# Capsule routing on 8 cores: one sequence transfer, a reordered match scale, longer score chunks in four banks, an earlier flag read

## The diff under test

- The host lays the sequence out in the two halves that the kernel wants, and one transfer loads it in place of two.
- Score chunks are 512 columns (five of 512, one of 400, a last one of 165; before six of 448 and one of 437), still seven for a group. Group 1's chunks go round four PSUM banks (the two of before and the two of the logits), group 0's still two.
- The last factor is no longer multiplied into the gain on VectorE: ScalarE scales the capsules by it in a new stage `weigh`, placed behind `attend` in the order, and the match weight goes into a matrix `user_gain` (128 x 32) that takes the place of the constant `user_of` in the matmul for `final`.
- SyncE reads the flag before the stores and branches on it after them.

```diff
--- before.py
+++ after.py
@@ -65,7 +65,9 @@
 MAX_BLOCK = max(BLOCK_TILES)
 PAIR = 2
 
-CHUNK = 448
+CHUNK = 512
+LAST_CHUNK = 165
+SCORE_BANKS = 4
 
 ROWS_UNDER_WAY = 3
 
@@ -77,6 +79,12 @@
 def constant_columns(users):
     groups = users // GROUP_USERS
     return {"ident": P, "same_user": P, "user_of": GROUP_USERS, "minus_own": K, "spread": groups * P, "list_user": users}
+
+
+def score_chunks(quarter):
+
+    starts = [*range(0, quarter - LAST_CHUNK, CHUNK), quarter - LAST_CHUNK]
+    return [(at, end - at) for at, end in zip(starts, [*starts[1:], quarter])]
 
 
 def columns(widths):
@@ -115,13 +123,13 @@
 shares:0.1 log:1.0 back_copy:1.0 length:1.0 one_plus:1.0 denominator:1.0 inverse:1.0 sum:0.2 factor:1.0 project:1.0
 spread_factor:1.0 share_bias:0.2 masked_sum:1.0 capsules:0.2 add_parts:1.0 scale:1.0 peak:1.0 shift:1.0 exp:1.0
 square:0.2 log:0.2 total:1.0 invert:1.0 coefs:1.0 coef_low:1.0 match:0.2 routes:1.0 shares:1.0 length:0.2 sum:1.1
-one_plus:0.2 denominator:0.2 inverse:0.2 factor:0.2 attend:0.2 share_bias:1.1 capsules:1.1 match_sum:0.2 high:1.1
+one_plus:0.2 denominator:0.2 inverse:0.2 factor:0.2 attend:0.2 weigh:0.2 share_bias:1.1 capsules:1.1 match_sum:0.2 high:1.1
 mid:1.1 low:1.1 turn_back:1.1 spread_bias:1.1 square:1.1 log:1.1 back_copy:1.1 length:1.1 one_plus:1.1 least:0.2
 denominator:1.1 inverse:1.1 factor:1.1 project:1.1 spread_factor:1.1 attention:0.2 gain:0.2 add_parts:1.1 scale:1.1
 accumulate:1.1 peak:1.1 shift:1.1 final:0.2 masked_sum:1.1 final_copy:0.2 exp:1.1 total:1.1 invert:1.1 coefs:1.1
 coef_low:1.1 score:0.0 score:0.1 routes:1.1 score_copy:0.0 shares:1.1 score_copy:0.1 sum:1.2 share_bias:1.2
 capsules:1.2 score:0.2 score:0.3 square:1.2 log:1.2 length:1.2 score_copy:0.2 score_copy:0.3 match:1.2 one_plus:1.2
-denominator:1.2 inverse:1.2 factor:1.2 attend:1.2 match_sum:1.2 score:0.4 score:0.5 least:1.2 attention:1.2
+denominator:1.2 inverse:1.2 factor:1.2 attend:1.2 weigh:1.2 match_sum:1.2 score:0.4 score:0.5 least:1.2 attention:1.2
 score_copy:0.4 gain:1.2 final:1.2 score:0.6 final_copy:1.2 score_copy:0.5 score_copy:0.6 score:1.0 score:1.1
 score_copy:1.0 score_copy:1.1 score:1.2 score:1.3 score_copy:1.2 score_copy:1.3 score:1.4 score:1.5 score_copy:1.4
 score_copy:1.5 score:1.6 score_copy:1.6
@@ -135,7 +143,7 @@
 
 
 def capsule_routing(nc, seq_in, table, tableT, params_in, row_params_in, consts_in, out):
-    USERS, SEQ = seq_in.shape
+    USERS, SEQ = seq_in.shape[0] // LIST_PARTS, seq_in.shape[1] * LIST_PARTS
     ITEMS = table.shape[0]
     GROUPS = USERS // GROUP_USERS
     assert GROUPS * GROUP_USERS == USERS and SEQ * COEF_SCALE < 65504
@@ -145,7 +153,7 @@
     assert USERS * LIST_PARTS == P and SEQ % LIST_PARTS == 0 and LIST_SLOTS < SLOTS <= LIST_PARTS * LIST_SLOTS
     PART_SEQ = SEQ // LIST_PARTS
     QUARTER = ITEMS // K
-    CHUNKS = -(-QUARTER // CHUNK)
+    CHUNKS = len(score_chunks(QUARTER))
     ORDER = schedule()
     PAIRS = [[(BLOCK_START[j] + u) // PAIR for u in range(0, BLOCK_TILES[j], PAIR)] for j in range(BLOCKS)]
     GROUP_PAIRS = TILES // PAIR
@@ -238,6 +246,7 @@
         match_in = per_group("match_in", [P, K])
         match_exp = per_group("match_exp", [P, K])
         weighted = per_group("weighted", [P, D])
+        user_gain = per_group("user_gain", [P, GROUP_USERS])
         final = per_group("final", [P, GROUP_USERS])
         outst = per_group("outst", [P, QUARTER])
 
@@ -394,7 +403,7 @@
             return high_half(exact[:, tile, j, :])
 
         def chunk(j):
-            return j * CHUNK, min(CHUNK, QUARTER - j * CHUNK)
+            return score_chunks(QUARTER)[j]
 
         def items_of(j, k):
 
@@ -426,6 +435,21 @@
             engine.wait_ge(flag_ready, 1)
             return engine.If(engine.value_load(flag[0:1, 0:1]) != 0)
 
+        def score_bank(n):
+
+            g, _ = SCORES[n]
+            return score[n % 2] if g < GROUPS - 1 else (score + logits_ps)[n % SCORE_BANKS]
+
+        def copied_before(n):
+
+            g, j = SCORES[n]
+            side = on_vector(g, j)
+            return score_copied[side], sum(on_vector(*SCORES[m]) == side for m in range(n + 1))
+
+        def bank_taken(n):
+
+            return [m for m in range(n) if score_bank(m) is score_bank(n)]
+
         def main_path_over(engine):
 
             engine.wait_ge(stored, 16 * len(SCORES))
@@ -443,9 +467,7 @@
 
         @block.sync
         def _(sp):
-            for part in range(LIST_PARTS):
-                at = SEQ - (part + 1) * PART_SEQ
-                sp.dma_start(seq[part * USERS:(part + 1) * USERS, :], seq_in[:, at:at + PART_SEQ]).then_inc(seq_landed, 16)
+            sp.dma_start(seq[:, :], seq_in).then_inc(seq_landed, 16)
 
             sp.wait_ge(weights_landed, 32)
             wait_rows(sp, GROUPS * TILES)
@@ -453,14 +475,16 @@
                 at, size = chunk(j)
                 here = slice(K * at, K * (at + size))
                 sp.dma_start(tableT_sb[:, here], tableT[:, here]).then_inc(chunk_landed[j], 16)
+            sp.wait_ge(flag_ready, 1)
+            over = sp.value_load(flag[0:1, 0:1])
             for n, (g, j) in enumerate(SCORES):
 
                 at, size = chunk(j)
-                sp.dma_start(out[g, :, at:at + size], outst[g][:, at:at + size])._wait_ge(score_copied[n % 2], n // 2 + 1
+                sp.dma_start(out[g, :, at:at + size], outst[g][:, at:at + size])._wait_ge(*copied_before(n)
                                                                                          ).then_inc(stored, 16)
             main_path_over(sp)
 
-            with overflowed(sp):
+            with sp.If(over != 0):
                 for n in range(GROUPS * CHUNKS):
                     g, j = divmod(n, CHUNKS)
                     at, size = chunk(j)
@@ -509,7 +533,7 @@
         @block.scalar
         def _(act):
             act.add_instruction(mybir.InstLoadActFuncSet(name=nc.get_next_instruction_name(), act_func_set_id=EXP_LN_SET))
-            act.wait_ge(seq_landed, 16 * LIST_PARTS)
+            act.wait_ge(seq_landed, 16)
             act.dma_start(consts[:, :], consts_in).then_inc(consts_landed, 16)
             act.dma_start(params[:, :], params_in).then_inc(weights_landed, 16)
             act.dma_start(row_params[:, :], row_params_in).then_inc(weights_landed, 16)
@@ -572,6 +596,10 @@
                                        )._wait_ge(coef_parts_ready[g], i + 1).then_inc(shares_ready[g], 1)
                 elif stage == "exp":
                     nc.scalar.activation(expd[g][:, :], shifted[g][:, :], ACT.Exp)._wait_ge(shifted_ready[g], i + 1).then_inc(expd_ready[g], 1)
+                elif stage == "weigh":
+
+                    nc.scalar.activation(weighted[g][:, :], caps_ps[g], ACT.Copy, scale=s["factor"]
+                                         )._wait_ge(factor_ready[g], STEPS).then_inc(weighted_ready[g], 1)
                 elif stage == "attention":
 
                     nc.scalar.activation(match_exp[g][:, :], match_ps[g], ACT.Exp, scale=-1.0, bias=s["match_max"],
@@ -584,7 +612,7 @@
                     if not on_vector(g, i):
                         at, size = chunk(i)
                         scored = SCORES.index((g, i))
-                        nc.scalar.copy(outst[g][:, at:at + size], score[scored % 2][:, 0:size])._wait_ge(score_ready, scored + 1).then_inc(score_copied[scored % 2], 1)
+                        nc.scalar.copy(outst[g][:, at:at + size], score_bank(scored)[:, 0:size])._wait_ge(score_ready, scored + 1).then_inc(copied_before(scored)[0], 1)
 
             with overflowed(act):
                 main_path_over(act)
@@ -638,7 +666,7 @@
 
 
 
-            nc.vector.tensor_scalar(wrap[:, :], seq[:, :], 0.0, float(ITEMS), ALU.is_lt, ALU.mult)._wait_ge(seq_landed, 16 * LIST_PARTS).then_inc(wrap_ready, 1)
+            nc.vector.tensor_scalar(wrap[:, :], seq[:, :], 0.0, float(ITEMS), ALU.is_lt, ALU.mult)._wait_ge(seq_landed, 16).then_inc(wrap_ready, 1)
             nc.vector.tensor_scalar(masked[:, :], seq[:, :], 0.0, GONE, ALU.is_equal, ALU.mult).then_inc(masked_marked, 1)
             then(nc.vector.tensor_tensor(item[:, :], seq[:, :], wrap[:, :], ALU.add)._wait_ge(wrap_ready, 1))
             nc.vector.tensor_scalar(is_last[:, :], item[:, :], float(ITEMS - 1), FAR, ALU.is_ge, ALU.mult).then_inc(last_marked, 1)
@@ -775,15 +803,13 @@
                     nc.vector.tensor_reduce(out=s["match_max"], in_=match_ps[g], axis=AX, op=ALU.min)._wait_ge(match_ps_ready[g], 1).then_inc(match_max_ready[g], 1)
                 elif stage == "gain":
                     nc.vector.reciprocal(s["match_inverse"], s["match_total"])._wait_ge(match_expd[g], 2).then_inc(gain_ready[g], 1)
-                    nc.vector.tensor_scalar(s["gain"], s["match_own"], s["match_inverse"], s["factor"], ALU.mult, ALU.mult
+                    nc.vector.tensor_scalar(user_gain[g][:, :], user_of, s["match_own"], s["match_inverse"], ALU.mult, ALU.mult
```

(24 more changed lines are left out.)

## What the kernel has to compute

```python
def squash(s):
    n = jnp.linalg.norm(s, axis=-1, keepdims=True)
    n2 = n * n
    return n2 / (1.0 + n2) * (s / (n + 1e-12))
# N_ITEMS = 12500, HIDDEN = 128, SEQ = 200, K = 4, ITERS = 3, BATCH = 512, all float32
mask = (seq != 0).astype(jnp.float32)
u = emb_table[seq] @ s_w + s_b                      # [b, s, K * HIDDEN]
u = u.reshape(b, s, K, HIDDEN).transpose(0, 2, 1, 3)
capsule_b = jnp.zeros((b, K, s))
for _ in range(ITERS):
    capsule_b = jnp.where(m == 0, -10000.0, capsule_b)
    c = jax.nn.softmax(capsule_b, axis=1)
    v = squash(jnp.einsum('bks,bksd->bkd', c, u))
    capsule_b = capsule_b + jnp.einsum('bksd,bkd->bks', u, v)
att = jnp.einsum('bd,bkd->bk', emb_table[seq[:, -1]], v)
w = jax.nn.softmax(att, axis=-1)
final = jnp.einsum('bk,bkd->bd', w, v)
score = final @ emb_table.T                         # [512, 12500]
```

## Where the time went without the edit

| what | value |
| --- | --- |
| time, median of 3 runs | 114.96 us (114.3 to 116.45) |
| the profiled execution's own time | 114.86 us |
| its span, slowest core (core 5) | 113.0 us; all cores 110.7 to 113.0 us |
| busy: PE, DVE, ACT, POOL | 71.8, 43.6, 27.3, 52.5 us |
| mean granted TensorE clock of core 5 | 0.674 |
| chain that ended last | PE 37%, POOL 17%, DVE 14%, issue 12% |
| stores of the scores | x14, 2.0 to 5.2 us from issue to landing |

### Profiler output for the unedited kernel

How to read it: one execution, slowest core, us unless ns; L and a number is a source line. 1 busy time by engine, 2 the same in 40 slices (tenths; PEclk the granted TensorE clock), 3 DMA queues, 4 the chain that set the end, 5 groups by cost and what they waited for, 6 DMA issues and landing times.

```text
span 113.0 us, 2293 instructions; the slowest of 8 cores (110.7 to 113.0 us)
## 1 busy us (share of the span) xinstructions
PE 71.8 (64%) x866; PEld 46.3 (41%) x866; DVE 43.6 (39%) x173; ACT 27.3 (24%) x86; POOL 52.5 (46%) x71
## 2 busy tenths in 40 slices
PE   0003999440703488803977699995779999999600
PEld 0002668240703454703734598693539353221100
DVE  2297400210402315248231869347466824213200
ACT  4042224110100122101301412233224244653300
POOL 6081889888989889888988810000000000000000
PEclk9999999955555555555555555559755555799996
DMA  0180010110110110111111189999993021347991
GB/s 9 9 237 4 20 43 24 36 32 20 44 36 20 34 27 22 40 37 23 30 39 33 28 244 422 251 277 300 320 324 144 6 100 65 118 179 258 187 212 43
DMA packets 4547, 12.13 MB, mean 107 GB/s; under 512 B 1057, under 2 KB 2849, under 8 KB 4530
## 3 DMA queue, kind: packets, MB, share of 16 engines
q1 hardware_dynamic: 3184, 9.65, 28.0%
q0 software_dynamic: 1056, 1.61, 5.8%
q10 hardware_dynamic: 290, 0.65, 1.9%
HBM read 9.23 MB, written 3.20 MB: 110 GB/s over the span
## 4 chain that ended last, share of the span: by engine, by line
PE 37%; POOL 17%; DVE 14%; issue 12%; another core or an unknown queue 5%; DMA 5%; ACT 3%; POOLq 1%; SPq 1%; DVEq 0%
POOL exact L487 12%; PE turned L874 11%; PE sums_bank L874 7%; PE capsules_bank L874 6%; PE logits_ps L874 6%; POOL exact L492 5%; PE turned L945 5%; DMA seq<-in_seq 3%; DMA exact<-in_table,index 2%; PE sums_bank L983 1%; DVE top L653 1%; DVE keys L655 1%; DVE partsT L703 1%; DVE exact L696 1%
## 5 line engine op out<-in xcount | busy, mean ns | idle before, releaser
L487 POOL DMA_INDIRECT exact<-in_table,index x32 | 33.8, 1057 | 7.6 <-issue 5.2
L945 PE MATMUL turned<-ident,exact 128*128 128x128 bf16 x96 | 12.0, 310 | 15.2 <-DVE exact L696 15.2
L945 PEld LDWEIGHTS turned<-ident,exact 128*128 128x128 bf16 x96 | 9.5, 142 | 18.0 <-DVE exact L696 17.1
L874 PE MATMUL turned<-tableT_sb,final 128*32 128x448 f32 (+1 forms) x112 | 14.9, 662 | 0.0
L492 POOL TENSOR_TENSOR exact<-exact 128x128 f32<-128x128 f32 x32 | 13.8, 432 | 1.2 <-DMA exact<-in_table,index 0.5
L696 DVE TENSOR_TENSOR exact<-exact 128x512 f32<-128x512 f32 (+1 forms) x10 | 5.8, 580 | 19.5 <-POOL exact L492 19.5
L544 ACT COPY partsT<-turned 128x384 f32<-128x384 f32 x8 | 3.8, 478 | 22.6 <-PE turned L945 22.6
L587 ACT COPY outst<-turned 128x448 f32<-128x448 f32 (+1 forms) x11 | 5.8, 532 | 6.9 <-PE turned L874 6.8
L874 PEld LDWEIGHTS sums_bank<-coef_parts,exact 128*128 128x128 bf16 x192 | 5.4, 104 | 4.9 <-DVE coef_parts L767 4.1
L703 DVE COPY partsT<-turned 128x384 f32<-128x384 f32 x8 | 4.4, 556 | 6.9 <-PE turned L945 6.0
L874 PE MATMUL sums_bank<-coef_parts,exact 128*128 128x16 f16 x192 | 5.8, 174 | 2.1 <-DVE coef_parts L767 1.9
(11 more groups left out here) (125 smaller groups left out, 102.2 us busy)
## 6 DMA issues: line engine op xcount, KB each, us to landing
tableT_sb<-in_tableT SPq DMA_DIRECT2D x6, 896.0 KB, 12.2
scores<-outst SPq DMA_DIRECT2D x12, 224.0 KB, 3.5
tableT_sb<-in_tableT SPq DMA_DIRECT2D x1, 874.0 KB, 20.1
exact<-in_table,index POOLq DMA_INDIRECT x32
scores<-outst SPq DMA_DIRECT2D x2, 218.5 KB, 4.0
params<-in_params ACTq DMA_DIRECT2D x1, 322.0 KB
consts<-in_consts ACTq DMA_DIRECT2D x1, 306.0 KB, 3.0
seq<-in_seq SPq DMA_DIRECT2D x2, 25.0 KB, 2.6
```

Of the source, the lines that this page charges most:

```text
L487: nc.gpsimd.indirect_dma_start(out=exact[:, n, 0, :], out_offset=None, in_=table, in_offset=bass.IndirectOffsetOnAxis(ap=index[:, g, t:t + ...
L874: return nc.tensor.matmul(out_, lhsT, rhs, start=start, stop=stop, skip_group_check=True)
L945: last = nc.tensor.transpose(dst[:, j * P:(j + 1) * P], part(g * TILES + pair * PAIR + j // X_PARTS, j % X_PARTS), ident16[:, :])
```

## Forecast, written ahead of the run

The prediction took a serial chain (index list, gathers, routing, group 1's last scores and stores) as the bound. It summed 0.5 + 0.45 + 0.15 - 0.4 + 0.6 = 1.3 us, 114.96 to about 113.6 us, range 112.3 to 115.0.

## On the chip

Run time went down by 2.5%.

The changed kernel took 111.87 us, the kernel before 114.9 us (medians of four runs each). The ratio is 0.9747, 95% interval 0.9695 to 0.9799: faster by 2.5%, about 2.9 us. The forecast was 113.6 us with a range of 112.3 to 115.0.

What follows compares the result with a forecast made beforehand.

Steps and rivals of the forecast that it cites:

- this first term: Start of the kernel: one sequence transfer issue fewer, half of 1.19 us, moves list, gathers and everything behind 0.5 us forward.
- The flag: End of the kernel: SyncE's flag load after the last store, 0.47 us, goes when read earlier; gain 0.45 us.
- The match: Group 1's match: VectorE's product leaves the path, about 0.35 us, ScalarE's weighing gives back 0.2 us; net gain 0.15 us.
- The price feared for ScalarE's weighing: In the match: a ScalarE pass of about 0.28 us between score copy and exponential gives back 0.2 us.
- The longer chunks: Score chunks before last sum and last match: 0.43 us more each, 0.86 us; chunk 6 saves 0.45 us; net cost 0.4 us.
- the second charge: The two longer score chunks before the last match grow by 0.43 us on the slow-clocked core.
- the rival in which the clock would turn against the kernel: Clock rises only mid last scores: 1600 columns cost 2.7 us more, about 117.5 us; slower by over 2% given 0.05.
- Four banks and the short last chunk: Final stretch: most of 0.75 us stalls and 0.25 us of last copy go; 0.6 of 1.0 us counted, stores saturating DMA.

## Review

### Why the prediction was too small

**The main cause is the single sequence transfer.** The kernel before with this transfer alone took 112.84 us, ratio 0.9828 (0.9733 to 0.9922), 2.0 us less; the changed kernel with the two old transfers back took 114.21 us, ratio 0.9982 (0.9902 to 1.0061), against 0.9747 (0.9695 to 0.9799) for the whole change. The traces show the same at the end of the routing: on the core that came last, group 1's match input stood at 96.6 us in the kernel before and at 97.1 us in the changed kernel with the two old transfers. It stood at 94.0 us with the one transfer alone, at 94.0 us with the whole change, and at 94.1 us with the old score chunks and banks put back. With two transfers again, but from the new layout, it stood at 95.1 us. Each of these is one execution. All the rest of the change together is worth 0.8 points (0.9 us) on top of the one transfer and 0.2 points without it, and neither is clear of its interval.

The step that failed is the size of this first term. The prediction had the right chain (list, gathers, routing, scores) and the right passage to the end, but put 0.5 us where the traces show 1.85. It charged half of the 1.19 us in which SyncE issued the two transfers. What the chain waits for is not the issue but the last landing: the second transfer is issued at about 1.64 us and lands 3.0 us later, at about 4.7 us, while the single one is issued at 1.06 us and lands 1.7 to 2.0 us later. The numbers were there to be read, in the view of the sequence loads of the kernel before (core 5):

```profile
L448 SPq DMA_DIRECT2D seq<-in_seq x2: 556/566/577, 1.1 to 1.7; - x2
...
DMA to landing us min/median/max: 2.1/2.6/3.0
```

The first alone would have been in at 1.06 + 2.1 = 3.2 us, so by this estimate dropping the second was worth 1.5 us, if one transfer of all rows lands as fast. With 1.85 in place of 0.5 the prediction's own sum gives 112.3 us; measured were 111.87, which is 0.4 us less and within the interval.

Two runs show what the 1.85 us are. Two transfers from the host's new contiguous layout left VectorE's start at 4.6 to 4.9 us, so the layout does nothing for the start. Two transfers issued at the same moment by SyncE and ScalarE brought it to 3.4 to 3.5 us on six of eight cores, so on these 1.3 us were the place behind another transfer in one queue. The other 0.55 us go with the faster issue and landing of one transfer of 128 rows (0.38 and 1.7 us, against 0.58 and up to 2.4 us for 64 rows beside 64 others). Cores 0 and 2, at 4.2 and 4.7 us, are not explained. The Trainium skill, "DMA: Bandwidth & Descriptors", section "Rules for kernel authors", says that two transfers to disjoint halves of the partitions serialize and that one of 128 partitions should be used. The traces agree, with 2.85 us against 4.74 us. The same place counts two issuing engines as no better than one; for this small load the measurement differs on six cores, with 3.4 us against 4.7 us, and it is the measurement that holds here.

**The flag, forecast as a gain of 0.45 us.** SyncE's load of the flag, 0.47 us behind the last landing, is gone from the end of the trace; it runs at 68.8 us. With this load alone put back behind the last store, the changed kernel had a ratio of 0.9667 (0.9534 to 0.9799), too wide to price it. The term stands on the trace alone.

**The match, forecast as 0.15 us net.** The change takes one product off VectorE and gives it to ScalarE. From VectorE's minimum to the matmul for the final vector it was 97.57 to 99.34 us, 1.77 us; it is now 94.72 to 96.28 us, 1.56 us. So 0.2 us. The price feared for ScalarE's weighing did not come: it takes 0.37 us, 94.53 to 94.90 us, and the exponential behind it had to wait for the minimum until 94.88 us anyway.

**The longer chunks, forecast as a cost of 0.4 us.** The prediction charged 0.43 us for each of two pairs of group 0's score chunks, at the low clock. Half of this was right. The first pair, at the low clock, takes 3.64 us in place of 3.21 us, the 0.43 us forecast. The second pair ran at the full clock on seven of eight cores, in 1.90 us, and on three of eight in the kernel before, in 1.69 us. On the slowest core before, the input of the match sum was ready at 95.82 + 0.29 = 96.11 us, but the matmul started at 97.05 us, behind this pair at the low clock:

```profile
95.82 0.29 DVE L772 TENSOR_SCALAR match_in<-consts,small 128x4 f32<-128x4 f32 x1
...
97.05 0.48 PE L874 MATMUL sums_bank<-match_in,consts 128*128 128x4 f32 x2
```

On the slowest core after, the input was ready at 94.25 us and the matmul started at 94.30 us:

```profile
93.96 0.29 DVE L800 TENSOR_SCALAR match_in<-consts,small 128x4 f32<-128x4 f32 x1
...
94.30 0.38 PE L900 MATMUL sums_bank<-match_in,consts 128*128 128x4 f32 x2 [0.32 <-DVE match_in L800]
```

So the second charge did not fall due there, and between these two executions there is a gain of 0.9 us in its place, which the prediction had not foreseen. That the clock was up by then is not shown to be the chunks' doing: with chunks of 448 it was up at 90 us on core 5 too, and with chunks of 512 behind the two old transfers it was still at 0.5 at 94 to 96 us on that core. So the rival in which the clock would turn against the kernel did not happen, and what set the moment of the rise in each execution is not settled. (Its price was also added up wrongly: 2.7 us on top of the forecast 113.6 us is 116.3 us; the 117.5 us it gave is about that much above the kernel before.)

**Four banks and the short last chunk, forecast as 0.6 us.** Up to the last store they do most of what was forecast: from the copy of group 1's final vector to the last store issued took 7.2 us on the slowest core before and takes 6.5 us. But the stores fill the DMA engines (share 1.05 before, 1.10 after). With the old chunks and banks put back into the changed kernel, core 2 had its match input at 91.4 us, issued its last store at 102.2 us and ended at 108.4 us; in the changed kernel these were 91.6, 100.8 and 108.7 us, and the slowest landing grew from 5.7 to 7.4 us. (With the old chunks this core ran its second pair at the low clock, so not all of the 1.4 us up to the last store is the chunks' and banks'.) The ratio with the old chunks and banks was 0.9776 (0.9687 to 0.9865), 0.3 points from the whole change and not clear of it. The prediction named the saturation and still booked 0.6 of 1.0 us; the two ratios put what arrives at 0.3 us, give or take about 1 us, so it is not shown to be more than nothing.

**What stays open.** The slowest core is behind before the last scores begin. In the traces of the kernels above, two cores of a chip (5 and 7, or 1 and 3) lose 0.5 to 3.5 us in the middle of the routing. On them VectorE stands for 2.4 to 3.5 us at a time and no releaser is found, so in the kernel before (core 5) and in the changed one (core 1):

```profile
58.44 0.42 DVE L707 TENSOR_REDUCE sums<-sums_bank 128x128 f32<-128x256 f32 x1 [3.48 <-remote]
```

```profile
57.41 0.43 DVE L735 TENSOR_REDUCE sums<-sums_bank 128x128 f32<-128x256 f32 x1 [3.54 <-remote]
```

On some cores the second stop comes later in the program, and ends between 61.4 and 62.9 us: on core 7 of the kernel before and of the changed kernel with the two old transfers back (VectorE 3.22 us in both), and on core 3 of the changed kernel with two transfers from two queues (3.20 us), but not in the kernel with two transfers from the new layout. So it does not go with the old transfers. Since the slowest core gives the time, such stops may be part of why taking the one transfer away again cost 2.7 us and adding it gave 2.0 us, where the start moved by 1.85 us; but these two figures do not differ by more than their intervals either. No run isolates the stops, and their cause stays open.

### What to carry to other kernels

A load at the head of a serial chain costs the time until its last byte has landed, not the time to issue it: take the slowest landing of the last transfer, and merge small loads to different partitions into one, or issue them from different queues. A faster producer ahead of saturated stores can move the last issue and not the end, as here with 1.4 us on core 2 and nothing at its end; look at the DMA share and at the landing times before booking it. And the cheapest part of a change can be its main one: put each part alone beside the whole.

### What the runs showed of the hardware

Two transfers of 25 KB on one idle queue land 2.0 to 2.4 us and 2.7 to 3.2 us after their issue, over the cores of the three kernels that have them, and VectorE starts on them at 4.4 to 4.9 us of the span; one of 50 KB lands after 1.7 to 2.0 us. The smaller transfer is the slower one to issue as well (0.57 us for 64 rows, 0.38 us for 128).

The clock's record was wrong on at least one core of each kernel. The changed kernel's core 1 has a mean granted clock of 0.988. Here are its window at the first two score chunks of group 0, and its first two pairs of such chunks in the timeline:

```profile
86.00:88.00 2.00, 2.00 (x10) 0.53 (x13) 1.52 (x7) 0.31 (x1) 0.00 (x0) 1.00 0.57 226
...
86.36 3.64 PE L900 MATMUL turned<-tableT_sb,final 128*32 128x512 f32 x16
...
92.08 1.90 PE L900 MATMUL turned<-tableT_sb,final 128*32 128x512 f32 x16
```

The same 16 matmuls take 3.64 us at 86 us and 1.90 us at 92 us, with the clock given as 1.00 both times. On core 5 they take 3.64 us where its clock is given as 0.50. So core 1 ran at the lower level, 1.2 GHz, at 86 us whatever the record says. The kernel before has such a core too: core 6, with a mean clock of 0.981, takes 3.21 us for its first pair of 448 columns, as core 5 does at 0.50, and 1.69 us for its second. The duration of one known matmul group is the safer witness.
